# Half of the projection matmuls of two graph-attention layers moved behind the first row terms, the first layer's taken in column halves

**Trace summary.** The page is one execution under the profiler, slowest core; times in us unless marked ns, Lnnn a source line. Parts: engine busy times, 40 slices in busy tenths (PEclk is TensorE's granted clock), DMA queues, the critical chain, the costliest instruction groups (busy, mean ns, idle before and its releaser), DMA issues.

```text
span 790.2 us, 7416 instructions
## 1 busy us (share of the span) xinstructions
PE 668.0 (85%) x2182; PEld 357.8 (45%) x2182; DVE 496.5 (63%) x1116; ACT 185.1 (23%) x311; POOL 192.0 (24%) x291
## 2 busy tenths in 40 slices
PE   2979999995839999959676969639989999999895
PEld 2534445551314546633364438624434545444442
DVE  5147776898851999414463445332279999999246
ACT  3010134020000010031362035240024444444011
POOL 2000000011100010000252024302128888886000
PEclk9989999998988998969789975559989999999998
DMA  9989758879889775700620000112217777776000
GB/s 258 288 185 254 161 131 199 236 245 261 336 303 234 222 251 186 297 9 0 254 119 1 0 0 1 41 31 92 67 36 205 213 220 216 212 216 181 0 13 27
DMA packets 30584, 122.47 MB, mean 155 GB/s; under 512 B 8912, under 2 KB 13384, under 8 KB 21720
## 3 DMA queue, kind: packets, MB, share of 16 engines
q1 hardware_dynamic: 18199, 64.32, 28.7%
q0 software_dynamic: 12352, 57.74, 23.5%
HBM read 120.48 MB, written 1.57 MB: 154 GB/s over the span
## 4 chain that ended last, share of the span: by engine, by line
PE 55%; DVE 18%; DMA 9%; issue 8%; ACT 6%; POOL 4%; DVEq 0%; SPq 0%; POOLq 0%; ACTq 0%
PE ps L1103 27%; PE ps L1141 10%; PE ps L1316 5%; DMA mixm<-basis_p_dram 5%; DVE mixm L742 4%; PE ps L1403 4%; POOL mats L473 3%; DMA mixm<-basis_d_dram 3%; DVE m_lo L1041 2%; DVE node L1050 2%; PE ps L1422 2%; ACT mats L617 2%; DVE oh_r L1054 1%; PE ps L1109 1%; DVE node L802 1%
## 5 line engine op out<-in xcount | busy, mean ns | idle before, releaser
L1141 PE MATMUL ps<-mixm,spread 120*128 120x512 f32 x256 | 121.7, 626 | 29.1 <-DMA mixm<-basis_p_dram 29.1
L742 DVE SCALAR_TENSOR_TENSOR mixm<-mixm,mixc 128x1024 f32<-128x1024 f32 x116 | 139.6, 1275 | 5.8 <-DMA mixm<-basis_d_dram 5.8
L1403 PE MATMUL ps<-w1b,node 128*128 128x512 f32 x198 | 103.8, 609 | 2.9 <-issue 2.9
L498 POOL DMA_INDIRECT node<-nodes_scratch,idx x99 | 96.1, 970 | 15.6 <-issue 7.7
L669 ACT ACTIVATE m_hi<-node 128x512 fp32r<-128x512 f32 x99 | 62.5, 631 | 135.3 <-DVE node L1050 101.0
L1141 PEld LDWEIGHTS ps<-mixm,spread 120*128 120x128 f32 x256 | 50.2, 201 | 90.0 <-issue 70.5
L461 POOL DMA_DIRECT2D mixm<-basis_d_dram x30 | 16.5, 551 | 276.3 <-DVE mixm L742 276.3
L473 POOL TENSOR_TENSOR mats<-mats 128x1152 f32<-128x1152 f32 x16 | 41.8, 2624 | 161.0 <-ACT mats L624 161.0
L1050 DVE TENSOR_TENSOR node<-node,ps 128x512 f32<-128x512 f32 x99 | 67.5, 682 | 11.9 <-issue 4.6
L1103 PE MATMUL ps<-node,mats 128*128 128x129 f32 (+1 forms) x288 | 54.5, 368 | 18.4 <-POOL mats L473 18.4
L1041 DVE SCALAR_TENSOR_TENSOR m_lo<-node,m_hi 128x512 fp32r<-128x512 f32 x99 | 67.7, 684 | 0.0
(11 more groups left out here) (209 smaller groups left out, 773.2 us busy)
## 6 DMA issues: line engine op xcount, KB each, us to landing
mixm<-basis_p_dram SPq DMA_DIRECT2D x32, 960.0 KB, 9.9
mixm<-basis_d_dram POOLq DMA_DIRECT2D x30, 1024.0 KB, 7.2
node<-edge_attr_dram SPq DMA_DIRECT2D x33, 192.0 KB
mixm<-ga_w_dram SPq DMA_DIRECT2D x2, 2048.0 KB, 19.4
mixm<-w_hh_dram SPq DMA_DIRECT2D x1, 3072.0 KB, 10.1
mixm<-w_ih_dram SPq DMA_DIRECT2D x1, 3072.0 KB, 17.1
node<-roots_dram SPq DMA_DIRECT2D x1, 2048.0 KB, 11.7
mixm<-ga_w1T_dram SPq DMA_DIRECT2D x1, 2048.0 KB, 9.6
```

What stands on the lines that cost most here:

```text
L498: nc.gpsimd.indirect_dma_start(out=got[:, q, :], out_offset=None, in_=nodes_dram, in_offset=bass.IndirectOffsetOnAxis(ap=idx[:, q // LC, q ...
L742: nc.vector.scalar_tensor_tensor(out=acc, in0=basis, scalar=scale, in1=acc, op0=ALU.mult, op1=ALU.add).then_inc(mix_done, 1)
L1141: ins = nc.tensor.matmul(bank[6 + n % 2], spread[0:KP, b // PB, 60 - ROWS * j:188 - ROWS * j], ring_p[0:KP, b % PS, m * F:(m + 1) * F], st ...
L1403: nc.tensor.matmul(bank[4 + q % 3], ea[:, q // LC, cols(q % LC)], w1b[:], start=True, stop=True).then_inc(pre_mm, 1)
```

**Starting point.**

| what | value |
|---|---|
| timed executions | 818.26, 811.83, 794.66 us; median 811.83 us |
| profiled execution | 791.96 us, span 790.2 us, granted TensorE clock 0.904 on the mean |
| TensorE matmuls busy | 668.0 us (85% of the span) |
| VectorE busy | 496.5 us (63%) |
| ScalarE busy | 185.1 us (23%) |
| GpSimd busy | 192.0 us (24%) |
| layer 0: stage one with the attention terms, then the rest | 349.19 to 382.22, to 424.40 us |
| layer 1: the same | 427.86 to 461.76, to 509.0 us |

**Task.**

```
def gat_conv(x, src, dst, W, att_src, att_dst, bias, heads, out_ch):
    h = (x @ W).reshape(N, heads, out_ch)
    a_src = einsum('nhc,hc->nh', h, att_src)
    a_dst = einsum('nhc,hc->nh', h, att_dst)
    e = leaky_relu(a_src[src] + a_dst[dst], 0.2)
    m = segment_max(e, dst); ex = exp(e - m[dst]); s = segment_sum(ex, dst)
    alpha = ex / (s[dst] + 1e-16)
    return segment_sum(h[src] * alpha, dst) + bias
h = relu(gat_conv(h, ..., W1, ...))         # 512 -> 8 heads x 128
out = gat_conv(h, ..., W2, ...)             # 1024 -> 8 heads x 64
x = x + log_softmax(out, axis=1)
```

**Change tried.** The table `HX` gives each projection output its tile, column half and bank. In layer 0 the first three outputs are the first column half (heads 0 to 3) of the three tiles, in banks 1, 2, 3, the last three the second half, in banks 2, 3, 2. In stage one the heads issue 2, 1, 2, 1, 2, 1, 2, 1 projection matmuls (`HX_AS`) instead of three each: 12 of 24. Of the other 12, four come behind the row terms of heads 0 and 1, and the rest behind the row terms that head 0 of stage two issues (eight in layer 1), or of heads 0 and 1 (four each, layer 0). An output that reuses a bank waits for the copy that frees it. The wait for all copies ahead of the row terms is gone; in layer 0 the matmuls of head 0 wait for the first three copies and those of head 4 for all six, in layer 1 those of head 0 wait for all three. On ScalarE the first three copies (layer 0) or the first one (layer 1) stand ahead of `low(0)`, and the others one by one behind the exponentials of heads 0, 1 and 2 (layer 0) or 0 and 1 (layer 1). No instruction of another kind is added or removed.

```diff
--- before.py
+++ after.py
@@ -337,9 +337,9 @@
         YB = [5, 0, 4, 5, 0, 4, 5, 0]
         OB = [1, 2, 3]
 
-        def hx_banks(g):
-
-            return ([0, 1, 2], 1) if g else ([0, 1, 2, 3, 6, 7], 2)
+        HX = [[(0, 0, 1), (1, 0, 2), (2, 0, 3), (0, 1, 2), (1, 1, 3), (2, 1, 2)],
+              [(0, 0, 1), (1, 0, 2), (2, 0, 3)]]
+        HX_AS = [2, 1, 2, 1, 2, 1, 2, 1]
 
         mean = node[:, 5888:5888 + F - D0]
         grz = tmp[:, 0:4, :].rearrange("p (b a) n -> p b (a n)", b=2)
@@ -598,13 +598,17 @@
                 act.wait_ge(aT_mm, g + 1)
                 nc.scalar.copy(aT, bank[4][0:40, 0:N]).then_inc(aT_ok, 1)
                 nc.scalar.copy(aT_hi[:], bank[4][0:HEADS, 0:N]).then_inc(aT_ok, 1)
-                banks, per = hx_banks(g)
-                for n, b in enumerate(banks):
-                    t, part = divmod(n, per)
+                heads = HEADS // (2 - g)
+
+                def hx_out(n):
+
+                    t, part, b = HX[g][n]
                     act.wait_ge(hx_mm, (2 * NT if g else 0) + n + 1)
-                    heads = HEADS // per
                     nc.scalar.copy(hx[g][:, t, part * heads:(part + 1) * heads, 0:nh],
                                    bank[b].rearrange("p (h n) -> p h n", h=heads)).then_inc(hx_ok, 1)
+
+                for n in range(1 if g else NT):
+                    hx_out(n)
 
                 def low(hd):
 
@@ -622,6 +626,9 @@
                 for hd in range(HEADS):
                     act.wait_ge(lr_ok, g * HEADS + hd + 1)
                     nc.scalar.activation(ex[:, hd % 3], ex[:, hd % 3], ACT.Exp).then_inc(exg_ok, 1)
+                    n = hd + (1 if g else NT)
+                    if n < len(HX[g]):
+                        hx_out(n)
                     if hd + 2 < HEADS:
                         low(hd + 2)
 
@@ -1297,12 +1304,23 @@
                     ins = nc.tensor.transpose(bank3(5, 40)[:, t, :], aT[:, cols(t)], ident[0:40, 0:40])
                 ins.then_inc(ac_mm, 1)
                 pe.wait_ge(ld_ga[g], 16)
-                banks, per = hx_banks(g)
                 pe.wait_ge(aT_ok, 2 * g + 2)
                 pe.wait_ge(aT_lo_ok, g + 1)
 
-                steps = [(n, c) for n in range(len(banks)) for c in range(kc)]
-                share = -(-len(steps) // HEADS)
+                steps = [(n, c) for n in range(len(HX[g])) for c in range(kc)]
+
+                def project(count):
+
+                    for n, c in steps[:count]:
+                        t, part, b = HX[g][n]
+                        if n >= NT and c == 0:
+                            pe.wait_ge(hx_ok, n - 1)
+                        ins = nc.tensor.matmul(bank[b], inT[:, c, cols(t)], ga_w[g][:, c, part * F:(part + 1) * F],
+                                               start=c == 0, stop=c == kc - 1)
+                        if c == kc - 1:
+                            ins.then_inc(hx_mm, 1)
+                    del steps[:count]
+
                 for hd in range(HEADS):
 
                     if hd == 1:
@@ -1311,12 +1329,7 @@
                         pe.wait_ge(far_ok, done + hd - 1)
                     chain(bank[4 + hd % 2][:, 0:N], [(pick[0:HEADS, hd:hd + 1].to_broadcast([HEADS, P]), s_)
                                                      for s_ in (aT_hi[:], aT_lo[:])]).then_inc(as_mm, 1)
-                    for n, c in steps[hd * share:(hd + 1) * share]:
-                        t, part = divmod(n, per)
-                        ins = nc.tensor.matmul(bank[banks[n]], inT[:, c, cols(t)],
-                                               ga_w[g][:, c, part * F:(part + 1) * F], start=c == 0, stop=c == kc - 1)
-                        if c == kc - 1:
-                            ins.then_inc(hx_mm, 1)
+                    project(HX_AS[hd])
                 pe.wait_ge(rc_ok, g + 1)
                 for t in range(NT):
                     ins = nc.tensor.transpose(bank[4][0:64, cols(t)],
@@ -1324,8 +1337,6 @@
                 ins.then_inc(rT_mm, 1)
                 pe.wait_ge(rT_ok, g + 1)
 
-                pe.wait_ge(hx_ok, 2 * NT + g * NT)
-
                 def row_terms(hd):
                     n = done + hd
                     if hd >= 2:
@@ -1337,12 +1348,19 @@
                                          pick[both, hd:hd + 1].to_broadcast([2 * HEADS, P]),
                                          rT[both, :], start=True, stop=True).then_inc(rb_mm, 1)
 
+                pe.wait_ge(far_ok, done + HEADS)
                 row_terms(0)
                 row_terms(1)
+                project(4)
                 for hd in range(HEADS):
                     n = done + hd
                     if hd + 2 < HEADS:
                         row_terms(hd + 2)
+                    project(8 if g else 4)
+                    if hd == 0:
+                        pe.wait_ge(hx_ok, 3 * NT if g else NT)
+                    if hd == HEADS // 2:
+                        pe.wait_ge(hx_ok, 3 * NT if g else 2 * NT)
                     pe.wait_ge(pg_ok, n + 1)
                     if n >= 2:
```

**Outcome.** The edit saved 1.3% of the run time.

Over 21 executions of each, the kernel before has a median of 800.64 us (787.68 to 818.26) and the changed one 793.73 us (777.35 to 812.91). The ratio, taken over the quicker executions of each, is 0.9871 with a 95% interval of 0.9824 to 0.9918: about 10 us less (6.9 us by the two medians), inside 2%.

What follows compares the result with a forecast made beforehand. It took TensorE's order to bound stage one and a loop over two heads stage two. Layer 0's -7.2 and layer 1's -4.2 us gave -11.4, set against a mean of 804.2: 793 us, range 776 to 808.

Steps and rivals of the forecast that it cites:

- Stage one: Both layers: slots of 2.46 us with two projection matmuls, 1.61 with one; 8.5 us less in each layer.
- its own sign: Listed signs of being wrong: slots near 3.3 us, layer 1's loop at 8 us, or the clock falling inside stage one.
- The price: Start of stage two: the clock's fall costs 1.6 us, from layer 0's first three projections taking 4.35 instead of 2.77 us.
- the slow rival: Layer 1's thinned stage one lets the clock fall and it stays down: +10 us in all, 802; chance 0.06.
- The dropped wait and SyncE's loads: Ahead of the row terms and in SyncE's queue: no gain, no cost; `hx_mm` = 6 about 8 us later than 382.11.
- Stage two of layer 0: Last matmul at +41 against +39.65 us, 1.3 us given back; head 0's matmuls start at +9.5.
- the gap: TensorE's idle time around the transposes ahead of stage two, 1.9 us before them; the clock probably still falls there.
- one later dip: Stage two of layer 0: one later fall to half clock adds 1.2 us, giving +40.5.
- Stage two of layer 1: Head 0's matmuls at +13.6, head 2's at +21.7: 4.3 us given back, with the half-clock loop behind as before.
- The rival by which the clock would hold through this stage: Layer 1's stage two at full clock, heads in the 8.05 us loop: -23 us, 769 by the profile's time; chance 0.07.
- The rival by which it holds over the gap: The clock doesn't fall ahead of stage two: 1.6 us more in each layer, -14.6 us; chance 0.17.
- The sum: Both layers: -7.2 us in layer 0 and -4.2 in layer 1, together -11.4 us.

Runs made afterwards that it cites:

- the filler runs: Extra unread 512-column matmuls in layer 1's stage two, added to the change (ratio 0.9725), the kernel before (0.9882) and the version with both layers in column halves (766.04 us).
- the ends version: The change with stage one's projections as 3, 1, 1, 1, 1, 1, 1, 3 in both layers; ratio to the kernel before 0.9761.
- the spread version: The change with stage one 3, 2, 1, 1, 1, 1, 1, 3, both layers in column halves, other projections over heads 0 to 3, extra matmuls in layer 1; ratio 0.988.
- column halves: The change with projections at stage one's ends, both layers in column halves, and extra unread matmuls in heads 2 to 7 of layer 1; median 766.04 us.

**Why the prediction was right, and where not.**

*Stage one* was right in its slots (2.45 and 1.60 us against 2.46 and 1.61), in the 1.85 us of idle time ahead of the transposes, and in layer 1's size (-8.6 against -8.5). In layer 0 the term was mis-sized: -8.5 forecast, -2.3 measured where the clock falls (four of the five traces with this stage), and -10.2 where it doesn't (18.11 against 28.35, since the kernel before has a short fall of its own). By its own sign, the clock falling inside stage one, the prediction was wrong in that layer. Two sentences failed. One is that before the change the clock was at 1.00 through stage one: it was at 0.50 from 355.5 to 358.9, and the 4.35 us of the first three projections are that fall. The price was taken from this row and the fall left out of the stage. The other is the one against the slow rival, that TensorE has no idle time inside the slots. It hasn't, and the clock stayed down for 17 us all the same. The rival named the mechanism and placed it in the wrong layer; its slot price was low as well (0.95 + 1.71 k forecast, 1.23 + 1.71 k measured). Layer 0 as a whole still came out even (-0.2 us): seven or eight projections ran at half clock, and not the 14 at which the saving is spent.

*The dropped wait and SyncE's loads* cost and gained nothing, as forecast. The loads were issued at 398.86 instead of 382.11, 16.7 us later and not 8, mostly since stage one was 6.3 us longer than forecast; still the way from the end of layer 1 to the first gather of the edge loop is the same (80.5 us before, 80.7 now).

*Stage two of layer 0*: +1.7 against +1.3 forecast. The clock was down from 380.3 to 387.1, over the gap, and one later dip came, as priced; head 0's matmuls started at +10.4, not +9.5, since the row terms themselves ran at half clock (1.01 against 0.62 us).

*Stage two of layer 1*: +4.6 against +4.3. Head 0 at +14.01 (+13.6 forecast), head 2 at +22.0 (+21.7), and half clock behind it. The rival by which the clock would hold through this stage did not come in the change; the filler runs show that it can be had.

*The clock* fell over the gap in all traces of the change. The rival by which it holds over the gap was seen only where the gap itself was filled (the ends version and those built on it).

*The sum* was -11.4. By the traces it is -4.2 where stage one of layer 0 loses the clock, and -13.1 where it doesn't (-9.1 and -4.0). The two ratios give -10.3 and -12.7 us, the two medians -6.9 and -5.3. So the sum lies among them by a mixture that I did not foresee. That 793 met 793.73 is partly luck: the four executions that it was set against have a mean of 804.2 us, 3.6 above the later median of 800.64, and this made up for a sum that was 4.5 larger than the difference of the medians.

Two things stay open. How often the clock falls in executions without a profile wasn't measured. And the ratios promise more than the traces' layers in all timed runs that have one, but for the spread version, by 1 to 9 us; the intervals of the change and of the kernel before with extra matmuls leave the layers' -4.2 and -0.9 us out. A mixture of clocks could explain it for the change, not for the other, whose layer 0 is untouched. So the stages' account is shown by traces, and the size of the gain in whole time only roughly.

**What to carry to other kernels.**

Work moved into an engine's idle time is worth what the stage it leaves loses, less what the first consumer behind it now waits: here 8.6 us less 4.6 in layer 1, until the consumer needed only half of the moved outputs. Cost a thinned stage at both clocks: a loop that is full and fast at 2.4 GHz can stay at 1.2 GHz for long after a fall (17.1 us here), and the place for its dense work was here the first slot and the last, next to idle time. Where a stage that was not touched scatters by 20 us, time the changed stages in the trace.

**What the runs showed of the hardware.**

A busy TensorE is not enough for the full clock. It was busy 16.00 of 16 us at 0.50 in stage one of layer 0, with slots of two or one matmuls of 512 columns between small ones of 8 rows; with three in the first slot the clock came back in 3.4 us. The Trainium skill (TensorE: Matmul & The Clock Gate, What's actually happening) has it that activity releases the throttle; with a busy engine read as the activity, as in the prediction, these rows are against it, and the measurement decides. In stage two of layer 1 the matmuls of a head have 65 columns, and nine extra ones of 512 columns in the layer held 1.00 for 33 us (the change) and 39 us (column halves). Without them it was at 0.50 for the last 29 us of the layer in the change, with TensorE busy 24.93 of 28 us, and for the last 43.7 us in the kernel before.
